# A linear-attention block on one core: the decay gates computed in rows, with the gate weights as stationary operand

### What does this kernel compute?

```python
# x: (8, 2048, 256), 16 heads of 64, f32 throughout
h = _layernorm(x) * (1 + ca) + sa
q = elu(h @ Wq) + 1;  k = elu(h @ Wk) + 1;  v = h @ Wv
a = sigmoid(h @ Wa + ba + 2.0)             # one decay per token and head
# scan over tokens, per head:
#   S = a*S + k v^T ;  z = a*z + k ;  out = (q S) / (q z + 1e-6)
x = x + ga * (out @ Wo)
# then an expert layer (8 experts, top 2), which the change does not touch
```

### What does the change do?

The gate matmuls take `Wa` as stationary operand and 128 tokens as moving one, so that heads come out on partitions. The 128 partitions hold four quarters (chunk parity f, half of the chunks th), 16 heads, each head twice (REP = 2), and 128 columns hold two chunks of 64. ScalarE reads the bank itself for the exponential, with bias and sign in one instruction; VectorE does the rest in one sequence of five in step 2. The transposes and the `a` job are gone, `a_row` and `lam_row` (16x512) become `a_rows` and `lam_rows` (128x128), and the rows go out in ten stores instead of seven. The stores are issued in step 3, their landing is waited for in step 4. The bias is loaded with eight small DMAs instead of one. The layout of rows_dram is changed with it.

```diff
-              (2, 1): ("z", 1, 0), (3, 0): ("v", 1, 1), (3, 1): ("a", 1, 0), (4, 0): ("v", 1, 2), (5, 0): ("v", 1, 3),
+              (2, 1): ("z", 1, 0), (3, 0): ("v", 1, 1), (4, 0): ("v", 1, 2), (5, 0): ("v", 1, 3),
...
-        ROW_STORES = 7
+        ROW_STORES = 10
+        def quarter(f, th):
+            return (f * 2 + th) * REP * HEADS
# SyncE, at the start
-            sp.dma_start(ba_raw[:, :], ba.partition_broadcast(128)).then_inc(small_loaded, 16)
+            for at in range(0, 128, REP * HEADS):
+                for r in range(REP):
+                    sp.dma_start(ba_raw[at + r:at + REP * HEADS - 1 + r:REP, :], ba.rearrange("(h o) -> h o", o=1))\
+                      .then_inc(small_loaded, 16)
# SyncE, store_rows
+                for f in range(2):
+                    at = f * 2 * REP * HEADS
+                    sp.dma_start(a_dst[f, :, 0, :, :].rearrange("p b n -> b p n"), a_rows[at:at + 61:4, :]).then_inc(rows_stored, 16)
+                sp.dma_start(a_dst[0, :, 1, :, :].rearrange("p b n -> b p n"), a_rows[66:127:4, :]).then_inc(rows_stored, 16)
+                sp.dma_start(a_dst[1, :, 1, :, 0:CK].rearrange("p b n -> b p n"), a_rows[2:63:4, CK:2 * CK]).then_inc(rows_stored, 16)
+                sp.dma_start(a_dst[1, :, 1, 0, CK:2 * CK], a_rows[34:63:4, 0:CK]).then_inc(rows_stored, 16)
+                sp.dma_start(a_dst[1, :, 1, 1, CK:2 * CK], a_rows[2:31:4, 0:CK]).then_inc(rows_stored, 16)
                 sp.wait_ge(lam_row_ready, T + 1)
+                for f in range(2):
+                    for th in range(2):
+                        at = quarter(f, th)
+                        sp.dma_start(lam_dst[:, th, :, f, :], lam_rows[at:at + REP * HEADS - 1:REP, :].rearrange("r (t i) -> r t i", t=2))\
+                          .then_inc(rows_stored, 16)
...
+                if u == 3 and exists(T + 1):
+                    store_rows(T + 1, 1 - s)
                 if u == 4 and exists(T + 1):
-                    store_rows(T + 1, 1 - s)
+                    sp.wait_ge(rows_stored, (T + 2) * 16 * ROW_STORES)
+                    sp.sem_inc(rows_seen)
# ScalarE
-                if job == "a":
-                    act.wait_ge(arow_ps, of + 1)
-                    after(act, rows_stored, of * 16 * ROW_STORES)
-                    act.activation(a_row[:, :], Q[0:HEADS, :], ACT.Copy).then_inc(a_row_ready, 1)
+                if job == "z":
+                    act.wait_ge(z_ps, of + 1)
+                    act.wait_ge(ba_ready, 1)
+                    after(act, a_step, of * 3)
+                    act.activation(a_exp[:, :], Q[:, 0:GT // 4], ACT.Exp, bias=neg_ba[:, 0:1], scale=-1.0).then_inc(z_exp, 1)
...
-                if u == 2 and exists(T + 1):
-                    act.wait_ge(zb_ready, T + 2)
-                    act.activation(a_tok[:, :, :], a_tok[:, :, :], ACT.Exp, scale=-1.0).then_inc(z_exp, 1)
# TensorE
                 if u == 3 and exists(T + 1):
-                    pe.wait_ge(zb_ready, T + 2)
-                if u == 4 and exists(T + 1):
-                    pe.wait_ge(a_row_ready, T + 2)
-                    pe.wait_ge(lam_row_ready, T + 2)
+                    pe.wait_ge(z_exp, T + 2)
...
-                for ch in range(NCH):
-                    for kt in range(KT):
-                        for at in range(0, CH, SLICE):
-                            mm = pe.matmul(Q[at:at + SLICE, ch * HEADS:(ch + 1) * HEADS],
-                                           h32[:, kt, ch * CH + at:ch * CH + at + SLICE],
-                                           wa[:, kt, :].rearrange("p (q h) -> p h q", h=2),
-                                           start=(kt == 0), stop=(kt == KT - 1))
+                for kt in range(KT):
+                    h_tok = h32[:, kt, :].rearrange("p (t f i) -> p t f i", t=NCH, f=2)
+                    for f in range(2):
+                        for th in range(2):
+                            at = quarter(f, th)
+                            mm = pe.matmul(Q[at:at + REP * HEADS, 0:GT // 4].rearrange("p (t i) -> p t i", t=2), wa[:, kt, :],
+                                           h_tok[:, 2 * th:2 * th + 2, f, :], start=(kt == 0), stop=(kt == KT - 1))
                 mm.then_inc(z_ps, 1)
-            def arow_job(T):
-                pe.wait_ge(a_ready, T + 1)
-                pe.wait_ge(zb_ready, T + 1)
-                for ch in range(NCH):
-                    mm = pe.transpose(Q[0:ROWS_B + HEADS, ch * CH:(ch + 1) * CH], a_cols[:, ch, :], ident[:, :])
-                mm.then_inc(arow_ps, 1)
# VectorE: z_out, sigmoid_step and decay_products (128x64 each, the scan 16x512) give way to
+            def decay_rows(T):
+                firsts = [t[:, :].rearrange("p (t i) -> p t i", t=2)[:, :, 0:1] for t in (a_first, a_rows)]
+                dve.wait_ge(z_exp, T + 1)
+                dve.tensor_scalar(a_exp[:, :], a_exp[:, :], 1.0, None, ALU.add).then_inc(a_step, 1)
                 after(dve, rows_stored, T * 16 * ROW_STORES)
+                dve.wait_ge(a_step, T * 3 + 1)
+                dve.reciprocal(a_rows[:, :], a_exp[:, :]).then_inc(a_step, 1)
+                dve.wait_ge(a_zero, 1)
+                dve.wait_ge(a_step, T * 3 + 2)
+                dve.tensor_copy(firsts[0], firsts[1]).then_inc(a_step, 1)
+                dve.wait_ge(a_step, T * 3 + 3)
+                dve.memset(firsts[1], 0.0).then_inc(a_row_ready, 1)
                 dve.wait_ge(a_row_ready, T + 1)
+                dve.tensor_tensor_scan(lam_rows[:, :], a_rows[:, :], a_first[:, :], 0.0, ALU.mult, ALU.add).then_inc(lam_row_ready, 1)
...
-                if u == 2 and exists(T + 1):
-                    sigmoid_step(T + 1, 0)
                 if exists(Ta):
...
                 if u == 2 and exists(T + 1):
-                    sigmoid_step(T + 1, 1)
-                    sigmoid_step(T + 1, 2)
+                    decay_rows(T + 1)
```

More of the change, by code:

```diff
@@ L52 @@
 LO = 32
-ROWS_B = 64
+REP = 2
 def after(eng, sem, count):
@@ L129, in adaln_block @@
     x1_dram = nc.dram_tensor("x1_dram", [NG, CH, NCH, D], F32, kind="Internal").ap()
-    rows_dram = nc.dram_tensor("rows_dram", [2, 2, PAIRS, 2, GT], F32, kind="Internal").ap()
+    rows_dram = nc.dram_tensor("rows_dram", [2, 2, 2, PAIRS, 2, 2, CH], F32, kind="Internal").ap()
     gates_dram = nc.dram_tensor("gates_dram", [2, BATCH, D], F32, kind="Internal").ap()
@@ L157, in attention_phase @@
         wo_hi, wo_lo = (sb("wo_" + h, [128, PT, D], F32R) for h in ("hi", "lo"))
-        wa = sb("wa", [128, KT, HEADS])
-        ba_raw = sb("ba_raw", [128, HEADS])
-        ba2 = sb("ba2", [128, HEADS])
+        wa_raw = sb("wa_raw", [128, KT, HEADS])
+        wa = sb("wa", [128, KT, HEADS * REP])
+        ba_raw = sb("ba_raw", [128, 1])
+        neg_ba = sb("neg_ba", [128, 1])
         ga = sb("ga", [128, BATCH, D])
         eye8 = sb("eye8", [128, NCK, CK])
-        first = sb("chunk_first", [128, 1])
-        later = sb("chunk_later", [128, 1])
         half_neg = sb("half_neg", [128, NCH])
@@ L181, in attention_phase @@
         v_sb = sb("v_sb", [128, NCH, HEADS, VW])
[L182 to L186, removed]
+        a_exp = sb("a_exp", [128, GT // 4])
+        a_rows = sb("a_rows", [128, GT // 4])
+        a_first = sb("a_first", [128, GT // 4])
+        lam_rows = sb("lam_rows", [128, GT // 4])
         a_bc = [sb(f"a_bc{i}", [128, GT]) for i in range(2)]
@@ L231, in attention_phase @@
         hT_ps = sem("hT_ps"); h32_ready = sem("h32_ready"); h_hi_ready = sem("h_hi_ready"); h_lo_ready = sem("h_lo_ready")
-        z_ps = sem("z_ps"); zb_ready = sem("zb_ready"); z_exp = sem("z_exp"); a_step = sem("a_step"); a_ready = sem("a_ready")
-        arow_ps = sem("arow_ps"); a_row_ready = sem("a_row_ready"); lam_row_ready = sem("lam_row_ready")
+        z_ps = sem("z_ps"); z_exp = sem("z_exp"); wa_ready = sem("wa_ready"); a_step = sem("a_step"); a_zero = sem("a_zero")
+        a_row_ready = sem("a_row_ready"); lam_row_ready = sem("lam_row_ready")
         rows_stored = sem("rows_stored"); rows_seen = sem("rows_seen"); a_loaded = [sem(f"a_loaded{i}") for i in range(2)]; lam_loaded = [sem(f"lam_loaded{i}") for i in range(2)]
@@ L268, in attention_phase @@
         SPLIT_AT = {0: (WQ,), 4: (WO0, WO1)}
-        SMALL = 3
+        SMALL = 1 + 4 * REP + 1
         MOD_A = 4
-        ROW_STORES = 7
+        ROW_STORES = 10
         SECTION = [0, 1, 3, 4]
+        def quarter(f, th):
+            return (f * 2 + th) * REP * HEADS
         def place(hd, ch):
@@ L288, in _ @@
             sp.dma_start(c_sb, c).then_inc(small_loaded, 16)
-            sp.dma_start(ba_raw[:, :], ba.partition_broadcast(128)).then_inc(small_loaded, 16)
-            sp.dma_start(wa[:, :, :], Wa.rearrange("(k p) n -> p k n", p=128)).then_inc(small_loaded, 16)
+            for at in range(0, 128, REP * HEADS):
+                for r in range(REP):
+                    sp.dma_start(ba_raw[at + r:at + REP * HEADS - 1 + r:REP, :], ba.rearrange("(h o) -> h o", o=1))\
+                      .then_inc(small_loaded, 16)
```

(78 more changed lines are left out.)

### Where does the old version spend its time?

One profiled execution on the slowest core, in us unless ns is written; L12 is line 12 of the kernel. 1 busy time (PEld: TensorE's weight loads), 2 busy tenths in 40 slices (PEclk: granted clock), 3 DMA queues, 4 the chain that ended last, 5 costly groups with the idle time before them and its releaser, 6 DMA issues. The chain is left out here.

```text
span 3354.6 us, 129353 instructions
## 1 busy us (share of the span) xinstructions
PE 3235.5 (96%) x51114; PEld 2748.1 (82%) x51114; DVE 2455.1 (73%) x6681; ACT 1812.7 (54%) x4492; POOL 1437.3 (43%) x1117
## 2 busy tenths in 40 slices
PE   7999999999999999999999999999987999999999
PEld 5888888888888888888888888888875888878887
DVE  6777777777777776777777777777756788878786
ACT  5666666666666666666666666666642322222321
POOL 4444445545544444455455444444431222222222
PEclk9999999999999999999999999999997999999999
DMA  4222222222222222222222322222212111111110
GB/s 150 75 76 78 80 79 79 79 73 75 83 90 79 76 79 76 79 79 77 74 75 81 92 78 77 78 77 79 72 43 83 46 44 39 51 39 39 51 39 26
DMA packets 158613, 238.74 MB, mean 71 GB/s; under 512 B 30216, under 2 KB 82488, under 8 KB 157752
## 3 DMA queue, kind: packets, MB, share of 16 engines
q1 hardware_dynamic: 158008, 230.33, 21.9%
HBM read 194.58 MB, written 35.67 MB: 69 GB/s over the span
## 5 line engine op out<-in xcount | busy, mean ns | idle before, releaser
L447 POOL TENSOR_TENSOR qs_sb<-lam_bc,qk_sb 128x512 f32<-128x512 f32 x256 | 534.0, 2086 | 1081.5 <-DVE qk_sb L945 980.1
L554 ACT ACTIVATE kd_sb<-bank_scores,decay 128x64 f32<-128x64 f32 x2048 | 446.2, 329 | 288.5 <-PE bank_scores L820 278.8
L928 DVE SCALAR_TENSOR_TENSOR s_mid<-s_mid,lam_bc,bank_dense 128x65 f32<-128x65 f32 x1536 | 433.4, 282 | 55.1 <-DVE s_mid L928 0.3
L455 POOL TENSOR_TENSOR oT_lo<-oT,oT_hi 128x512 fp32r<-128x512 f32 x256 | 327.4, 1279 | 79.4 <-ACT oT_hi L531 79.1
L513 ACT ACTIVATE qk_sb<-bank 128x512 f32<-128x512 f32 x512 | 316.7, 619 | 54.0 <-PE bank L596 36.4
L1140 POOL TENSOR_TENSOR acc<-acc,gb 128x512 f32<-128x512 f32 x64 | 82.9, 1296 | 583.3 <-DVE acc L1312 559.8
L515 ACT ACTIVATE qk_sb<-qk_sb 128x512 f32<-128x512 f32 x512 | 323.3, 631 | 16.2
L980 DVE TENSOR_TENSOR p_sb<-bank_scores,decay 128x512 f32<-128x512 f32 x256 | 176.5, 689 | 206.7 <-ACT kd_sb L554 204.8
L594 PE MATMUL bank<-wv_hi,h_hi 128*128 128x256 f32 x1024 | 307.3, 300 | 7.1 <-DVE qk_sb L943 4.0
L951 DVE TENSOR_TENSOR_SCAN decay<-a_bc,eye 128x512 f32<-128x512 f32 x256 | 310.9, 1214 | 2.4 <-DMA a_bc<-rows_dram 2.4
L1312 DVE SCALAR_TENSOR_TENSOR acc<-bank,comb,acc 128x256 f32<-128x256 f32 x512 | 229.9, 475 | 107.5 <-ACT acc L1180 97.0
(11 more groups left out here) (198 smaller groups left out, 8605.5 us busy)
## 6 DMA issues: line engine op xcount, KB each, us to landing
a_bc<-rows_dram SPq DMA_DIRECT2D x512, 128.0 KB, 3.0
lam_bc<-rows_dram SPq DMA_DIRECT2D x512, 128.0 KB
x_in<-in_L_attn_x_dram SPq DMA_DIRECT2D x32, 512.0 KB, 5.6
x_res<-in_L_attn_x_dram SPq DMA_DIRECT2D x32, 512.0 KB, 4.0
x_dram<-x_res SPq DMA_DIRECT2D x32, 512.0 KB, 2.9
x<-x_dram SPq DMA_DIRECT2D x32, 512.0 KB, 3.3
out_dram<-x SPq DMA_DIRECT2D x32, 512.0 KB, 2.9
ew_raw<-in_L_ffn_expert_W_dram SPq DMA_DIRECT2D x8, 256.0 KB, 5.5
```

Source lines behind the costliest of these rows:

```text
L447: pool.tensor_tensor(qs_sb[:, na, :], lam_bc[na][:, :], q_sb, ALU.mult).then_inc(qs_ready, 1)
L455: pool.tensor_tensor(oT_lo[:, u, :], oT32[:, :], oT_hi[:, u, :].bitcast(F32), ALU.subtract).then_inc(oT_lo_ready, 1)
L554: ins = act.activation(kd_sb[:, t, hd * DH:(hd + 1) * DH], KTR[:, hd, t * CK:(t + 1) * CK], ACT.Copy, scale=decay[:, hd, t, CK - 1:CK])
L928: dve.scalar_tensor_tensor(dst, src, lam_bc[nb][:, (ch + 1) * CK - 1:(ch + 1) * CK], U[ch], ALU.mult, ALU.add).then_inc(state_step, 1)
```

### What were the times without the change?

| what | value |
| --- | --- |
| profiled execution, its own time / span | 3356.36 us / 3354.6 us |
| TensorE matmul busy | 3235.5 us (96%), 51114 instructions |
| VectorE / ScalarE / GpSimd busy | 73% / 54% / 43% |
| mean granted TensorE clock | 0.99 |
| attention phase, about | 0 to 2513 us |
| VectorE's six gate operations of a group | 0.22, 0.18, 0.54, 0.26, 0.25, 1.22 us |
| SyncE waiting for the stored rows (L338) | 39.7 us, 32 times |
| SyncE, one issue of a small load at the start | 0.37 to 0.47 us |

### Faster or slower?

Run time stayed within half a per cent, down by 0.19%.

The changed kernel takes 3345.86 us (median of 15 runs, 3340.94 to 3350.5); the kernel before takes 3352.58 us on the same chips (15 runs). The ratio is 0.9981, 95% interval 0.9974 to 0.9988: faster by about 6.7 us, where 35 were forecast. The measured time lies above the forecast range of 3300 to 3340. The profiled execution has a span of 3344.1 us, 10.5 us less than the one before.

What follows compares the result with a forecast made beforehand. The prediction took TensorE to bound the attention phase (busy 96%). A net 1.3 us a group, 42 us over 32 groups, less 3 us once and perhaps 0.2 given back, was taken as 35 us off: 3317 us, range 3300 to 3340.

Steps and rivals of the forecast that it cites:

- 1.3 were forecast: TensorE's attention phase: 1.8 us a group removed, new gate job about 0.45 added; net gain 1.3, 42 us over 32 groups.
- Gate job: TensorE, between last value projection and scores: old 64 matmuls cost 0.74 us a group; new job about 0.45, in turn 1.8.
- TensorE's wait for the product scan gone: Query projection after the key projection no longer waits for the 1.22 us product scan: about 0.7 us a group saved.
- Transposes of the decay rows gone: TensorE: four transposes, 0.60 us busy, push the scores out by about 0.36 us a group; removed.
- VectorE's block: VectorE's gate work falls from 2.7 to about 1.9 us a group, one lump before the next keys; perhaps 0.2 given back.
- The decays' load behind ten issues (3.3 us) still lands before its scan: The decays' load, queued behind ten issues taking 3.3 us, still lands before the scan that reads it.
- Three microseconds once at the start for seven more small loads: Seven more small DMA issues ahead of the first x load, about 0.42 us each, cost 3 us once.
- The way to slower: Column groups in turn, plus VectorE's lump and late decay load costing 1 us more a group: about 3370 us; slower 0.05.
- column groups in turn: New gate job's four TensorE column groups run one after another, taking 1.8 us: job gains nothing, 1.1 us lost.
- The sum: Whole kernel: 42 us net gain over 32 groups, 3 us start cost, perhaps 0.2 us given back; 35 us taken off.

### Why the forecast missed

**The main cause.** The change takes about 1.4 us a group off TensorE's path, where 1.3 were forecast, and gives most of it back because the load of the spread decays (`a_bc`) stands in SyncE's queue behind the ten row stores. With the load issued ahead of the stores and nothing else altered the kernel takes 3314.75 us instead of 3345.86: that order cost 31 us. The load went out 9.8 us after the one before it, where it had been 1.2: SyncE issued nothing from 1012.5 to 1014.92, until VectorE had the rows, and the ten stores then took 6.2 us. The Trainium skill, "DMA: Bandwidth & Descriptors", section "Anatomy of one DMA — SWDGE (gpsimd) path", says where such a wait is spent: "any semaphore wait happens on the issuing sequencer before dispatch". That section is on transfers issued by GpSimd; the trace shows the same of SyncE, with the 2.4 us just named.

The measured parts close the sum: 45 us gained on TensorE's path, 8 us because the 128x256 matmuls from step 6 of a group to step 1 of the next, where the change has no work, start closer together (0.117 us instead of 0.119, cause not shown), less 31 us for the late load, 13 for VectorE's block and 3 at the start, make 6 us; measured are 6.7.

Point by point:

- *Gate job, 0.45 us for 16 instructions of 128 columns if the four column groups run side by side, 1.8 us in turn: right.* They start within 0.64 - 0.27 = 0.37 us. The slot between value projection and scores shrank from 1.02 to 0.78 us, and is 0.28 without a gate job, so the job takes 0.50. The Trainium skill, "TensorE: Matmul & The Clock Gate", section "Part 3: Packing small matmuls — row/col tiling", says that array tiles can run several matmuls at once. The trace agrees for tiles of 128 rows and 32 columns: one starts every 0.025 us, where the old kernel's transposes of 128 columns started 0.11 us apart.
- *TensorE's wait for the product scan gone, 0.7 us a group: right.* The scores of steps 3 and 4 are 0.68 us closer, and the query projection follows the key projection's last matmul at 0.24 us.
- *Transposes of the decay rows gone, 0.36 us: right as work, but not as time in the changed kernel.* The distance of steps 2 to 3 stayed (8.44, 8.46 us), as a wait for the keys took the place of the transposes.
- *VectorE's block is 1.9 us, and its slack takes it up with 0.2 us given back: length right (1.92 us), price wrong.* The slack was taken as an average over the step, not at the place where the block stands. TensorE stood idle for 0.5 to 0.6 us before the value projection of step 3, waiting for the keys, in nearly every group. With the load issued first and the stretch ahead of the keys shortened by 0.6 us (the addition and a layer-norm operation moved out of it), the kernel took 3301.83 us against 3314.75 with the load alone: 13 us, 0.4 us a group, and not 0.2.
- *"The decays' load behind ten issues (3.3 us) still lands before its scan": the step that failed.* The 3.3 us priced the ten new stores at about what the old ones took, 0.3 us each. The new stores took 0.47 to 0.69 us each, 6.2 us together, and the load left at 1021.23 and not at about 1018.2 (1014.92 + 3.3). VectorE's decay scan waited for it in about every group (43.7 us over 34 waits), and TensorE's wait for the outputs behind it rose from 4.2 to 16.7 us. With four of the ten stores moved behind the load, which then left 3.75 us after the rows were ready, the scan's wait fell to 1.7 us and the time to 3318.4 us: at the forecast 3.3 us the load would have been on time. That it is the four stores' issue time that counts, and not their data in flight, follows from the load's own time to land, which was the same 3.9 us behind all stores and ahead of them.
- *Three microseconds once at the start for seven more small loads: right in size, by luck.* The eight bias loads took 5.05 us to issue, 0.63 each and not 0.42, and x was asked for at 6.97 us where it had been 2.18; but only 2.7 us of these 4.8 reached the first scores.
- *The way to slower.* It named VectorE's block and the late load, which were what happened, but tied them to column groups in turn, which did not. It priced both together at 1 us a group; they took 0.4 and 0.86 (steps 4 to 6). Its 3370 us do not follow from its terms: 1.8 us removed and 1.8 added, 1 us more a group and 3 at the start give about 3387.
- *The sum.* The forecast's own terms, 42 less 3 less 32 times 0.2, give 33 us off and not 35. That the kernel with the load issued first came within 3 us of the forecast 3317 is luck in part: VectorE's block cost 13 us and not 6, and 8 us came from steps that no term named.

But for the closer matmuls, the gains and losses were in the forecast with the right signs. Two sizes were off, both for things that had to stay off the critical path: the issue time of a store of another shape, and slack taken as an average.

### What carries over to other kernels?

Where stores are put ahead of a load in one queue, add up their issue times in the new shape and the wait for their data, and set this against the time at which the load's reader comes. If it can be turned round, issue the load first. Two delays on different engines need not add: while the load was late, shortening VectorE's block was worth 2 us by the medians (of executions 11 us apart), and with the load on time 13.

### What did the runs show of the hardware?

- The time of a store's issue on SyncE did not go with its size (medians). 8 rows of 256 bytes took 0.30 us from neighbouring partitions in the kernel before, and 0.65 to 0.68 us from every fourth partition after; these are the smallest stores and, of the new ones, the slowest. 8 rows of 2048 bytes took 0.30 us before. From every fourth partition, 16 rows of 512 bytes took 0.55 us in two stores and 0.475 in a third, and 16 rows of 256 bytes 0.475. A `lam_rows` store, 16 rows in two runs of 256 bytes each, took 0.595, and each of the eight bias loads of 16 values 0.63. The shape is not all: the first of the old stores took 0.49 us and the second, of the same shape, 0.31. What sets the time was not tried.
- A VectorE reciprocal took 0.54 us on 128x64 and 0.95 on 128x128, the addition 0.18 and 0.22: twice the columns cost much in the one and little in the other.
- A VectorE scan took 1.22 us on 16x512, 1.21 on 128x512 and 0.43 on 128x128: its time follows the length of a row and not the number of rows.
